# A graph network on one core: the two node stages carried out block by block inside the stages that feed them

**Profile.** The page is one execution under the profiler, slowest core; times in us unless marked ns, Lnnn a source line. Parts: engine busy times, 40 slices in busy tenths (PEclk is TensorE's granted clock), DMA queues, the critical chain, the costliest instruction groups (busy, mean ns, idle before and its releaser), DMA issues. The chain is left out here.

```text
span 9668.8 us, 130702 instructions
## 1 busy us (share of the span) xinstructions
PE 5712.2 (59%) x27621; PEld 4854.8 (50%) x27622; DVE 5496.6 (57%) x17892; ACT 1000.3 (10%) x2907; POOL 6699.3 (69%) x6835
## 2 busy tenths in 40 slices
PE   4877788875666666655655555555534444444467
PEld 3776677764555555554434444444333333333356
DVE  5555555555666666664567677767643333333334
ACT  0111111110000000003411111111100000000024
POOL 3777777776777777773277777777677777777721
PEclk6566666666777777776777777777755555555568
DMA  7444454453444444433566666666622222222231
GB/s 186 132 133 132 131 132 132 132 132 102 113 114 114 113 113 113 113 98 98 153 150 156 158 156 156 158 157 156 149 51 52 52 52 52 52 52 52 51 36 32
DMA packets 1182216, 1067.59 MB, mean 110 GB/s; under 512 B 283939, under 2 KB 1018615, under 8 KB 1181383
## 3 DMA queue, kind: packets, MB, share of 16 engines
q1 hardware_dynamic: 964951, 613.82, 24.9%
q0 software_dynamic: 217216, 453.23, 18.5%
HBM read 764.78 MB, written 301.69 MB: 110 GB/s over the span
## 5 line engine op out<-in xcount | busy, mean ns | idle before, releaser
L1803 POOL DMA_INDIRECT d_rows<-messages,d_idx x1764 | 1681.5, 953 | 579.1 <-issue 527.8
L869 POOL DMA_INDIRECT slot_tab<-p_rows,p_slot_idx x1664 | 1638.9, 985 | 521.3 <-issue 437.8
L1550 POOL DMA_INDIRECT b_qs<-q_tab,b_gat_idx x1664 | 1635.8, 983 | 508.2 <-issue 445.0
L1045 POOL DMA_INDIRECT a_xs<-x,a_gat_idx x1664 | 1572.9, 945 | 534.8 <-issue 446.2
L1819 PE MATMUL d_sum_ps<-d_rows,d_hot 128*128 128x128 f32 x3528 | 909.5, 439 | 1351.3 <-DMA d_rows<-messages,d_idx 916.6
L1819 PEld LDWEIGHTS d_sum_ps<-d_rows,d_hot 128*128 128x128 f32 x3528 | 785.4, 328 | 1475.4 <-issue 1434.4
L1842 DVE TENSOR_TENSOR s_work<-s_work,d_sum_ps 128x128 f32 x1764 | 506.4, 287 | 1364.0 <-PE d_sum_ps L1819 1173.4
L1568 PE MATMUL b_kv_ps<-b_win,b_hot_t 128*128 128x256 f32 x3328 | 1118.5, 506 | 171.6 <-DVE b_hot_t L1681 135.0
L1072 PE MATMUL a_slot_ps<-a_slots,a_slot_hot 128*128 128x132 f32 x3528 | 714.6, 354 | 791.4 <-DVE a_slot_hot L1116 697.8
L1568 PEld LDWEIGHTS b_kv_ps<-b_win,b_hot_t 128*128 128x128 f32 x3328 | 857.4, 266 | 380.5 <-DVE b_hot_t L1681 165.2
L1072 PEld LDWEIGHTS a_slot_ps<-a_slots,a_slot_hot 128*128 128x128 f32 x3528 | 600.3, 249 | 891.8 <-issue 487.0
(11 more groups left out here) (231 smaller groups left out, 7774.9 us busy)
## 6 DMA issues: line engine op xcount, KB each, us to landing
a_slots<-slot_tab SPq DMA_DIRECT2D x196, 594.0 KB
p_attr_t<-edge_attr SPq DMA_DIRECT2D x416, 256.0 KB, 2.9
messages<-b_message SPq DMA_DIRECT2D x416, 256.0 KB, 2.6
p_rel<-rel_rows SPq DMA_DIRECT2D x416, 128.0 KB
b_rel<-rel_rows SPq DMA_DIRECT2D x416, 128.0 KB, 4.0
b_win<-kv_win SPq DMA_DIRECT2D x416, 128.0 KB, 3.9
d_rows<-messages,d_idx POOLq DMA_INDIRECT x1764, 2.5
slot_tab<-p_rows,p_slot_idx POOLq DMA_INDIRECT x1664
```

Source lines behind the costliest of these rows:

```text
L869: pool.indirect_dma_start(sh.slot_tab, bass.IndirectOffsetOnAxis(ap=slot_idx[:, k, u:u + 1], axis=0), rows[:, k, u, :], None).then_inc(sca ...
L1045: pool.indirect_dma_start(xs[:, k, u, 0:D], None, x, bass.IndirectOffsetOnAxis(ap=gat_idx[:, k, u:u + 1], axis=0)).then_inc(gathered[k], 16)
L1550: pool.indirect_dma_start(qs[:, k % 4, u, :], None, sh.q_tab, bass.IndirectOffsetOnAxis(ap=gat_idx[:, k % 4, u:u + 1], axis=0)).then_inc(g ...
L1803: pool.indirect_dma_start(rows[:, k, u, :], None, sh.messages, bass.IndirectOffsetOnAxis(ap=idx[:, k, u:u + 1], axis=0)).then_inc(gathered ...
```

**Starting point.**

- median of 3 runs: 9667.13 us (9665.75 to 9667.71)
- profiled execution: 9670.79 us, span 9668.8 us
- GpSimd busy: 6699.3 us, 69%
- PE busy: 5712.2 us, 59%
- VectorE busy: 5496.6 us, 57%
- ScalarE busy: 1000.3 us, 10%

**Task.**

```python
# layer 0: means over both directions of the edges
in_mean, out_mean = seg(x[src], dst) / n, seg(x[dst], src) / n
y = ln(x + x @ W_self + b_self + 0.5 * (in_mean @ W_s2d + b_s2d) + 0.5 * (out_mean @ W_d2s + b_d2s))
# layer 1: attention with 8 heads over the edges, then two node layers
q, k, v = (LN(y, g1, be1) @ W + b for W, b in ((Wq, bq), (Wk, bk), (Wv, bv)))
scores = einsum("ehd,ehd->eh", q[src], k[dst]) / 4 + edge_attr @ Wc + bc
probs = softmax of scores over the edges with the same dst
messages = probs * v[dst]
x1 = y + zeros.at[src].add(messages) @ Wo + bo
x2 = x1 + relu(LN(x1, g2, be2) @ W1 + b1) @ W2 + b2      # 128 -> 512 -> 128
return ln(y + x2)
```

**Patch.** In the regular case (edges sorted and spread as this input's are) `stage_sums` does the work of `stage_first_nodes` too, and `stage_collect` that of `stage_last_nodes`. One block of nodes goes with each turn: its first parts in turn block + 8 of the sum stage and in turn block + 11 of the collect stage, the later parts one to three turns later. The numbers added to the table stage say whether every block is complete by then; where one isn't, the general path is taken. After the last turn with sums, five and four turns hold node work alone. What GpSimd did in the node stages (the q, k, v biases, the two sums with y, a copy) is done by VectorE and ScalarE, a block at a time. The collect stage takes 108 turns of 16 slot tiles, 1,728 tiles in all, in four places; k and v are not stored a second time. Semaphores, tiles, weight loads and the bodies of the parts on PE, ScalarE and SyncE are left out below; they do per block what the node stages do for one of their 7 blocks.

```diff
+FIRST_LAG = 2 * SLOTS
+COLLECT_TURN = SLOTS * QUAD
+LAST_LAG = 11
+COLLECT_TURNS = 108
+NEXT_BLOCKS = TURNS - FIRST_LAG
...
-                stage_sums(nc, sh, x, in_sum, out_sum)
+                stage_sums(nc, sh, x, w, in_sum, out_sum)
             with nc.Else():
                 general_aggregate(nc, sh, src, dst, x, attr_cols, w, in_sum, out_sum)
-            stage_first_nodes(nc, sh, x, w, in_sum, out_sum)
+                stage_first_nodes(nc, sh, x, w, in_sum, out_sum)
...
-                stage_collect(nc, sh, msg_sum)
+                stage_collect(nc, sh, w, msg_sum, out)
             with nc.Else():
                 general_scores(nc, sh, src, dst, scores)
                 general_sums(nc, sh, src, dst, scores)
                 general_messages(nc, sh, src, dst, scores, msg_sum)
-            stage_last_nodes(nc, sh, w, msg_sum, out)
+                stage_last_nodes(nc, sh, w, msg_sum, out)
...
+class BlockPass:
+    def __init__(self, eng, q, lag, counts=(), dmas=(), several=()):
+        self.turn, self.eng, self.whole = q, eng, isinstance(q, int)
+        self.block = Pass(eng, q - lag if self.whole else eng.snap(q - lag), counts, dmas, several)
+def at_block(bp, part, d=0):
+    if not bp.whole or 0 <= bp.block.q + d < BLOCKS:
+        part(bp.block, d)
+def block_of(it, d, size=1):
+    b = it.q * size + d * size
+    return slice(b, b + size) if isinstance(it.q, int) else bass.ds(b, size)
+def run_sum_blocks(eng, turns, values, counts=(), dmas=(), several=()):
+    def one(q, slot_work, more, nodes, sums=True, loop=False):
+        bp = BlockPass(eng, q, FIRST_LAG, counts, dmas, several) if nodes else None
+        turns(Pass(eng, q, **values) if loop else Pass(eng, q), slot_work, more, bp, sums)
+    one(0, True, True, False)
+    with eng.Fori(1, FIRST_LAG) as q:
+        one(q, True, True, False, loop=True)
+    for q in range(FIRST_LAG, FIRST_LAG + 4):
+        one(q, True, True, True)
+    with eng.Fori(FIRST_LAG + 4, SLOT_TURNS - 1) as q:
+        one(q, True, True, True, loop=True)
+    one(SLOT_TURNS - 1, True, False, True)
     with eng.Fori(SLOT_TURNS, TURNS - 1) as q:
-        turns(Pass(eng, q, **values), False, False)
-    turns(Pass(eng, TURNS - 1), False, False)
-def stage_sums(nc, sh, x, in_sum, out_sum):
+        one(q, False, False, True, loop=True)
+    one(TURNS - 1, False, False, True)
+    for q in range(TURNS, BLOCKS + FIRST_LAG + 3):
+        one(q, False, False, True, sums=False)
...
+            def turns(it, slot_work, more, bp, sums):
+                if bp:
+                    at_block(bp, store_y, -2)
                 if more:
...
+            def turns(it, slot_work, more, bp, sums):
                 for k in range(SLOTS):
                     if slot_work:
                         for g in GROUPS_AT[k]:
                             slot_sums(it, g)
-                    sums(it, k)
-            run_sum_turns(pe, turns, dmas=(1,), several=((16 * QUAD, 1),))
+                    if bp and k == 0:
+                        at_block(bp, first_layer, -1)
+                        at_block(bp, qkv, -3)
+                    if bp and k == 2:
+                        at_block(bp, turn_terms)
+                        at_block(bp, turn_normed, -2)
+                    if sums:
+                        sums_of(it, k)
+            run_sum_blocks(pe, turns, dict(dmas=(1,), several=((16 * QUAD, 1),)), counts=(-3, -2, -1, 1), dmas=(1,))
...
+            def turns(it, slot_work, more, bp, sums):
+                if bp:
+                    at_block(bp, lambda it, d: norm2.roots(act, eps, it, d), -2)
+                    at_block(bp, means)
+                    at_block(bp, lambda it, d: norm1.roots(act, eps, it, d), -1)
+                    at_block(bp, turned_out)
+                    at_block(bp, normed_out, -2)
+            run_sum_blocks(act, turns, dict(), counts=(-3, -2, -1, 1))
...
+            def counts_of(it, d):
+                wait(dve, inverted, it.before(d))
+                dve.tensor_scalar(count[:, 0:1], in_sum[:, block_of(it, d), D], 1.0, 2.0, ALU.max, ALU.mult)
+                dve.tensor_scalar(count[:, 1:2], out_sum[:, block_of(it, d), D], 1.0, 2.0, ALU.max, ALU.mult)\
+                    .then_inc(counted, 1)
+                wait(dve, counted, it.after(d))
+                wait(dve, mean_set, it.before(d))
+                dve.reciprocal(inv[:], count[:]).then_inc(inverted, 1)
+            def first_sum(it, d):
+                wait(dve, first_made, it.after(d))
+                wait(dve, y_set[0], it.before(d))
+                dve.tensor_tensor(first[:], mid_ps[:, 0, :], b_all[:], ALU.add).then_inc(first_set[0].sem, 1)
+                norm1.moments(dve, it, d)
+            def y_of(it, d):
+                wait(dve, norm_set[0], it.before(d))
+                norm1.rescale(dve, it, d)
+                norm2.moments(dve, it, d)
+            def qkv_sum(it, d):
+                wait(dve, qkv_made, it.after(d))
+                wait(dve, q_stored, it.before(d, 16))
+                wait(dve, kv_stored, it.before(d, 48))
+                dve.tensor_tensor(qkv_out[:], qkv_ps[:], b_qkv[:], ALU.add).then_inc(qkv_set, 1)
+            def turns(it, slot_work, more, bp, sums):
                 last = isinstance(it.q, int) and it.q == TURNS - 1
-                windows = load_quads(nc, dve, sh.quad_blocks, it, BLOCKS - 1)
+                if sums:
+                    windows = load_quads(nc, dve, sh.quad_blocks, it, BLOCKS - 1)
                 for k in range(SLOTS):
-                    go_ahead(it, last, k, index, 3)
+                    if sums:
+                        go_ahead(it, last, k, index, 3)
                     if slot_work:
                         for g in GROUPS_AT[k]:
                             t = it.q * GROUP_TURN + g * TRIPLE
@@ -1139,8 +1382,19 @@
                             if more or not d:
                                 slot_spread(it, d, gg)
                             slot_add(it, g, blocks)
-                    add(it, k, *windows[2 * k:2 * k + 2])
-                    go_ahead(it, last, k, spread, 2)
+                    if sums:
+                        add(it, k, *windows[2 * k:2 * k + 2])
+                        go_ahead(it, last, k, spread, 2)
+                    if bp and k == 0:
+                        wait(dve, sum_added[SLOTS - 1], it.before() if sums else TURNS)
+                        wait(dve, slot_added[-1], it.before() if slot_work else SLOT_TILES)
+                        at_block(bp, counts_of)
+                    if bp and k == 1:
+                        at_block(bp, first_sum, -1)
+                        at_block(bp, lambda it, d: norm2.rescale(dve, it, d), -2)
+                        at_block(bp, qkv_sum, -3)
+                    if bp and k == 3:
+                        at_block(bp, y_of, -1)
...
+def collect_tiles(it, d, k):
+    t = it.q * COLLECT_TURN + (d * SLOTS + k) * QUAD
     return slice(t, t + QUAD) if isinstance(it.q, int) else bass.ds(t, QUAD)
-def stage_collect(nc, sh, msg_sum):
+def run_collect_blocks(eng, turns, values, counts=(), dmas=(), several=()):
+    def one(q, nodes, sums=True, loop=False):
+        bp = BlockPass(eng, q, LAST_LAG, counts, dmas, several) if nodes else None
+        turns(Pass(eng, q, **values) if loop else Pass(eng, q), bp, sums, not loop and q == COLLECT_TURNS - 1)
+    one(0, False)
+    with eng.Fori(1, LAST_LAG) as q:
+        one(q, False, loop=True)
+    for q in range(LAST_LAG, LAST_LAG + 4):
+        one(q, True)
+    with eng.Fori(LAST_LAG + 4, COLLECT_TURNS - 1) as q:
+        one(q, True, loop=True)
+    one(COLLECT_TURNS - 1, True)
+    for q in range(COLLECT_TURNS, BLOCKS + LAST_LAG + 3):
+        one(q, True, sums=False)
...
-        N = TRIPLE
...
+            def turns(it, bp, sums, last):
+                if bp:
+                    at_block(bp, load_y)
+                    at_block(bp, store, -3)
...
+            def turns(it, bp, sums, last):
+                for k in range(SLOTS):
+                    if bp and k == 1:
+                        at_block(bp, turn_messages)
+                        at_block(bp, feed_in, -2)
+                    if bp and k == 3:
+                        at_block(bp, attend)
+                        at_block(bp, turn_normed, -1)
+                        at_block(bp, feed_out, -2)
+                    if sums:
+                        sums_of(it, k)
+            run_collect_blocks(pe, turns, dict(several=((16 * QUAD, 1),)), counts=(-3, -2, -1, 1))
...
+            def turns(it, bp, sums, last):
+                if bp:
+                    wait(act, added[-1], it.before() if sums else COLLECT_TURNS * COLLECT_TURN)
+                    at_block(bp, copy)
+                    at_block(bp, normed_out, -2)
+                    at_block(bp, lambda it, d: norm1.roots(act, eps, it, d), -1)
+                    at_block(bp, lambda it, d: norm2.roots(act, eps, it, d), -3)
+                    at_block(bp, messages_out)
```

(134 more changed lines are left out.)

284 lines of the change are left out of this document (225 added, 59 removed).

**Forecast.** The prediction took VectorE and GpSimd as both full in the first sum stage, with room in the last gather stage. From 9667 us it took 784 us saved and added 450 us for blocks: 9333 us, range 9100 to 9520 us.

**Effect.** Change in run time: -3.3%.

The kernel took 9346.8 us (9342.9 to 9348.8) against 9666.4 us: a ratio of 0.9669 (0.9652 to 0.9686), faster by 320 us.

A forecast was written before the change was run, and what follows sets the result against it.

The forecast's parts named there:

- That VectorE was full in the sum stage: First sum stage: VectorE, busy 698 us of 1000, has hardly any slack while slot work runs; a turn takes 20 us.
- The rival of the forecast: Sum stage: VectorE has slack that the gaps hide, so the time falls towards 8885 us; no chance of its own given.
- The price of a block: Turns with both slot work and a block: about 5 us added to each of 90, 450 us in all.
- The operations: VectorE, per block: some thirteen operations, most at 0.17 to 0.29 us, come to 3.3 us.
- small bubbles of 0.16 us between dependent steps: VectorE, per block: some eight steps each wait 0.16 us for the one before.
- What is saved: Both node stages and 36 gathers removed, less 115 us given back: about 784 us.
- The two stretches without gathers: Node stages, 4413 to 4844 and 9246 to 9669 us: 431 and 422 us removed.
- The 36 gathers fewer: Last gather stage: 36 of 1764 gathers go, at 1.27 us each, 46 us.
- The drains: Five node-only passes after the last sum, four after the last gather, with start-up and last stores: 115 us, a guess.
- That the last gather stage has room: Last gather stage: VectorE busy 380 us of 1000 and PE 410, so a block fits into the gaps.
- The way to a slower kernel: In-order waits between PE, ScalarE and VectorE add 10 us a turn, 900 us against 784: 9783 us; slower given 0.05.

The follow-up runs named there:

- the run meant to test it: Kernel before, with thirteen more numbers made from the loop counter on VectorE in each looped turn of the sum stage, used by nothing; 9674.2 us, 0.9999.

**Why the prediction was right, and where its terms were off.**

The forecast was 9333 us (9100 to 9520); the kernel took 9346.8 us, 320 us less than before. The main cause is a trade in two places. The two node stages, 853 us without gathers, shrank to 82 us of drains, and 36 fewer gathers gave 39 us. Against this the first sum stage became 493 us longer, since VectorE, which had hardly any slack there, now also does the node operations of a block in 90 of its turns: GpSimd's idle time before its gathers grew from 535 to 925 us, in waits for the indices that VectorE makes, and the gathers themselves took 103 us more.

**That VectorE was full in the sum stage: right, and the step that all hung on.** It was read from gaps that ended on nothing but issue or VectorE's own last add, at 70% busy. With the node operations of the whole change left out, and everything else kept, the sum stage fell from 2587 to 2332 us (one execution). With only the last node stage moved, VectorE waited 0.8 us in a turn of 20.8 us for sums of PE, so its own turn is about 20.0 us, as long as the turn before the change. Two more VectorE operations in each of 98 turns of the kernel before, 120 us of work, made it 97 us slower, which fits with a slack of 0.24 us in a turn; but these 97 us stand in the trace as gathers of 1003 instead of 945 ns, with GpSimd never waiting for VectorE, so that run by itself could also be read as the added operations slowing the gathers. The rival of the forecast, that VectorE has slack and the time falls towards 8885 us, did not come about: the turn became 5.6 us longer.

**The price of a block, 5 us a turn, 450 us in all: near, 493 us measured, and differently made.** The operations were forecast at 3.3 us and their rows add up to 3.2 us. The rest was to be small bubbles of 0.16 us between dependent steps and a little register work, 1.7 us. Leaving out the operations took 2.8 us a turn away, and 2.6 us stayed, mostly as longer gaps at the head of a turn (1.5 us before, 2.4 us after) and before the slots' one-hot matrices. This is the term that was too small, by about 0.5 us a turn (43 us). It is little new work: VectorE's sequencer loads registers seven times a turn before and after, in 6.2 us, but with the node operations left out 5.0 us of its loads ran while VectorE did nothing, where it had been 3.1 us. Loads that an operation used to cover are thus 1.8 of the 2.6 us. This is read from the traces; the run meant to test it added nothing to the engine's program.

**What is saved: 784 us forecast, 810 us measured.** The two stretches without gathers were read exactly (431 and 422 us). The 36 gathers fewer were put at 46 us and gave 39 us, since a gather of that stage then took 1.272 us instead of 1.268 us. The drains, put at 115 us as a guess, were 41.1 and 41.3 us. These 26 us and 11 us before and between the stages nearly cancel the 43 us above, and that they do is luck. It is why the sum, 334 us forecast, lies within 6 us of the 328 us of the profiled execution and 14 us of the 320 us of the medians.

**That the last gather stage has room: right.** VectorE went from 380 to 494 us in 1000 and PE from 410 to 527 us, while GpSimd's gathers kept their pace (789 instructions against 796). VectorE's waits for PE's sums, 938 us of 1800 before, shrank to 587 us and so were not used up. PE's granted clock in that stretch was 0.50 before, the lower of its two levels (1.2 GHz), and 0.59 after, with more to do; whether that added to the room is not shown.

**The way to a slower kernel, a turn 10 us longer through in-order waits,** did not come about: after the change no gap of VectorE in 1000 us of the sum stage ends on PE or ScalarE.

**What the prediction did not see: nearly all of the gain is the second half's.** With only the last node stage moved the kernel took 9366.4 us, 0.9685 (0.9669 to 0.9701) of before; the whole change is at 0.9669 (0.9652 to 0.9686), whose interval overlaps with it. With only the first node stage moved it took 9750.6 us, 78 us more than before. The forecast's own terms said so for the first half (450 us against 431 us less its drain), but it did not draw the conclusion. The two halves do not add up (306 us gained, 78 us lost, 320 us gained by both) because in the kernel with the last stage alone the unchanged sum stage ran 76 us longer, all of it in gathers of 991 instead of 945 ns; a second trace of that kernel showed the same. Some 200 gathers that began while VectorE was on a one-hot make 67 of these 76 us; in the kernel before 8 gathers were that long. In the whole change GpSimd waits for VectorE there, so that longer gathers would be hidden; this is argued, not shown. Why the two engines meet so in that one program is not shown.

**What to carry to other kernels.**

Before work is folded into a loop, ask for each engine what its gaps end on, not how busy it is: VectorE at 70% with every gap its own was as full as GpSimd, and at 38%, waiting for PE's sums, it took a block for almost nothing. Price the fold as operations plus what surrounds them (here 2.6 us a turn beside 2.8 us of operations, mostly register loads that no operation covered any more; one case, so no fixed share), and put it against the stage that it removes, one stage at a time. Run each half alone: of two folds that together gave 320 us, one gave 306 us and the other lost 78 us by itself. And when an operation is added to find out whether its engine has slack, look at what it does to the other engines' operations before reading the time: here gathers became longer by all that the kernel did.

**What the runs showed of the hardware.**

A gather that takes 0.94 us grew to as much as 1.39 us when it began while VectorE was on a wide operation that reads both inputs from SBUF. Three pieces of the timeline of the kernel before with more work for VectorE (start, length, in us):

```profile
3408.04 0.29 DVE L1108 TENSOR_TENSOR a_sums<-a_sums,a_sum_ps 64x132 f32 x1
3408.36 0.69 DVE L1098 TENSOR_TENSOR a_hot<-iota,rel_cols 128x512 f32<-128x512 f32 x1
3408.49 1.39 POOL L1047 DMA_INDIRECT a_xs<-x,a_gat_idx  x1 [0.30 <-issue]
...
3413.92 0.94 POOL L1047 DMA_INDIRECT a_xs<-x,a_gat_idx  x1 [0.30 <-issue]
3414.03 0.69 DVE L1098 TENSOR_TENSOR a_hot<-iota,rel_cols 128x512 f32<-128x512 f32 x1
...
3414.71 0.69 DVE L1137 TENSOR_TENSOR a_spare<-iota,ident 128x512 f32<-128x512 f32 x1
3415.17 1.05 POOL L1047 DMA_INDIRECT a_xs<-x,a_gat_idx  x1 [0.30 <-DVE a_gat_idx L1093]
```

In the first piece 0.56 us of the one-hot were still to come, and the gather lost 0.45 us; in the last 0.23 us were to come, and it lost 0.11 us. In the second the gather came first and lost nothing. In both cases the gather lost what was left of VectorE's operation less some 0.12 us. The same holds beyond these rows: of 1320 gathers of this stage, 259 began with more than 0.15 us of such a 128x512 operation to come, and each lost the rest less 0.12 to 0.13 us; 163 began as long before the end of an add that reads one of its inputs from PSUM, and none lost anything. The mean gather of the sum stage was 945 ns before, where gathers that began during a one-hot did so in its last 0.13 us or its first 0.04 us and lost nothing (413 of 1320), 1003 ns in the kernel of these rows, where in each turn two took 1.38 us and one 1.04 us, and 1007 ns after the change. All three repeat turn by turn; what differs is where in the turn the two engines stand to each other. The Trainium skill (SBUF — State Buffer, Who interferes with whom) says that a VectorE instruction with two SBUF inputs contends with a GpSimd instruction that reads SBUF, and that the order of issue decides which of them blocks; the rows of 1.39, 0.94 and 1.05 us bear this out for the gathers, whose indices lie in SBUF. VectorE's operation that came second in the middle piece was not held up, though: it took 0.69 us like the others. So a loop's time can hang on how its two engines fall in step: the 76 us of the unchanged sum stage, above, fit with that.
